# One batch's start-up in a fused decoder layer: new order of two stores, of the late value pieces, and another engine for seven key splits

### What is the reference?

```python
q = x @ Wq.T + bq
k = context @ Wk.T + bk
v = context @ Wv.T + bv
q = q.reshape(B, T, H, d).transpose(0, 2, 1, 3)      # H = 16 heads, d = 16
...
scores = jnp.einsum('bhtd,bhcd->bhtc', q, k) / jnp.sqrt(jnp.asarray(d, x.dtype))
attn = jax.nn.softmax(scores, axis=-1)
out = jnp.einsum('bhtc,bhcd->bhtd', attn, v)
out = out.transpose(0, 2, 1, 3).reshape(B, T, D)
return out @ Wo.T + bo
```

### What does the change do?

In the prologue the value pieces that are left (five) follow each six maxima items from the start, instead of each eight after the first twelve. SyncE issues the loads of group 0's keys ahead of the store of the queries, and the loads of group 1 ahead of the store of key half 1. GpSimd instead of VectorE splits the seven pieces of key half 1 in the first batch.

```diff
@@ prologue_items
     todo, late = maxima_items(0), v[SC - V_IN_K:]
-    out, todo = out + todo[:12], todo[12:]
-    for item in late:
-        out, todo = out + [item] + todo[:8], todo[8:]
-    assert not todo
+    while todo:
+        out += todo[:6] + late[:1]
+        todo, late = todo[6:], late[1:]
     return out + [("shift", 0)]
@@ sync
             spill_k(0, 0)
+            load_group(0, 0, "k")
             spill_q(0)
-            load_group(0, 0, "k")
             load_group(0, 0, "q")
+            load_group(0, 1)
             spill_k(0, 1)
-            load_group(0, 1)
             load_group(0, 2)
             load_group(0, 3)
@@ gpsimd
             pool.wait_ge(consts, 16 * NCONST)
+            pool.wait_ge(split_done, split_no(0, "k", 1, 0))
+            for item in k_pieces(1):
+                split_k(pool, nc.gpsimd, 0, item[1], item[2], done(LEADER, item))
             pool.wait_ge(drained_a, done(LEADER, ("v", V_ORDER[-1])))
@@ vector
-                elif item[0] == "k":
+                elif item[0] == "k" and item[1] == 0:
                     split_k(dve, nc.vector, 0, item[1], item[2], NTH[n])
```

### What did one profiled run look like?

One profiled execution on the slowest core, in us unless ns is written; L12 is line 12 of the kernel. 1 busy time (PEld: TensorE's weight loads), 2 busy tenths in 40 slices (PEclk: granted clock), 3 DMA queues, 4 the chain that ended last, 5 costly groups with the idle time before them and its releaser, 6 DMA issues. The chain is left out here.

```text
span 1871.3 us, 38670 instructions
## 1 busy us (share of the span) xinstructions
PE 1738.7 (93%) x13810; PEld 1044.8 (56%) x13810; DVE 1440.4 (77%) x2987; ACT 1193.1 (64%) x2503; POOL 536.5 (29%) x640
## 2 busy tenths in 40 slices
PE   6888857899999999999999999999999998789999
PEld 5777745456546645645654664564565332457875
DVE  5888876788888898888888889888888893374355
ACT  4333321378778777887877887787788777525531
POOL 2101100523133153233314315222331000045675
PEclk9999986699999999999999999999999998699999
DMA  6000009306333530830633363074063200335564
GB/s 204 2 2 1 2 6 194 75 1 130 71 72 95 106 72 31 160 76 6 129 72 72 87 114 71 25 159 80 10 127 78 32 1 1 126 120 152 175 192 129
DMA packets 67436, 152.29 MB, mean 81 GB/s; under 512 B 12384, under 2 KB 39008, under 8 KB 67104
## 3 DMA queue, kind: packets, MB, share of 16 engines
q1 hardware_dynamic: 60432, 131.20, 30.6%
q0 software_dynamic: 6816, 18.62, 3.7%
HBM read 95.82 MB, written 53.23 MB: 80 GB/s over the span
## 5 line engine op out<-in xcount | busy, mean ns | idle before, releaser
L1486 DVE TENSOR_REDUCE x_mx<-x_ps 128x1 f32<-128x512 f32 x1536 | 957.9, 682 | 156.9 <-PE x_ps L1097 112.2
L1381 ACT ACTIVATE x_probs<-x_ps 128x512 f32<-128x512 f32 (+1 forms) x1664 | 873.5, 600 | 281.1 <-PE x_ps L1241 280.9
L1241 PE MATMUL x_ps<-x_qst,x_kst 50*128 50x512 f32 (+1 forms) x1664 | 620.2, 445 | 23.2 <-ACT x_probs L1381 22.7
L1223 PE MATMUL x_ps<-x_probs,x_vst 128*17 128x512 f32 (+1 forms) x3328 | 445.4, 608 | 6.7 <-ACT x_ou L1358 4.8
L1241 PEld LDWEIGHTS x_ps<-x_qst,x_kst 50*128 50x128 f32 (+1 forms) x1664 | 276.0, 183 | 111.9 <-ACT x_probs L1381 100.0
L1097 PE MATMUL x_ps<-x_kst,x_qst 48*128 48x512 f32 x826 | 316.8, 416 | 1.6
L1175 PE MATMUL x_ps<-x_kst,x_qst 48*128 48x512 f32 x710 | 270.7, 477 | 16.2 <-DMA x_qst<-q_parts 9.4
L1175 PEld LDWEIGHTS x_ps<-x_kst,x_qst 48*128 48x128 f32 x710 | 118.7, 196 | 180.8 <-DVE x_mx L1486 134.5
L1097 PEld LDWEIGHTS x_ps<-x_kst,x_qst 48*128 48x128 f32 x826 | 153.8, 186 | 11.4 <-DVE x_mx L1486 10.4
L2024 POOL DMA_INDIRECT f_xt<-rows_x,f_ids x78 | 78.3, 1004 | 240.2 <-DVE f_ids L2201 202.1
L1415 POOL TENSOR_TENSOR x_vst<-x_kp,x_bv 128x320 f32<-128x320 f32 x32 | 27.9, 872 | 389.7 <-ACT x_kp L1332 361.2
(11 more groups left out here) (254 smaller groups left out, 2829.9 us busy)
## 6 DMA issues: line engine op xcount, KB each, us to landing
x_kst<-k_parts SPq DMA_DIRECT2D x192, 200.1 KB, 9.2
k_parts<-x_kp SPq DMA_DIRECT2D x16, 1601.0 KB, 5.5
x_kp<-in_ctxT SPq DMA_DIRECT2D x8, 1601.0 KB, 7.8
x_qst<-q_parts SPq DMA_DIRECT2D x192, 64.0 KB, 6.1
sorted_y<-f_yt SPq DMA_DIRECT2D x26, 384.0 KB
q_parts<-x_qp SPq DMA_DIRECT2D x8, 1024.0 KB, 4.4
x_all<-in_x SPq DMA_DIRECT2D x8, 512.0 KB, 3.9
rows_x<-f_xn SPq DMA_DIRECT2D x8, 512.0 KB, 7.9
```

Of the source, the lines that this page charges most:

```text
L1223: m = pe.matmul(ps[32 * j:32 * j + HD + 1, PV, :], vst[g][0:w, q, j, :], probs[0:w, slot, :], start=q == 0, stop=q == SC - 1)
L1241: pe.matmul(ps[0:w, n % S_BANKS, :], kst[g][rows, pair, c * P:c * P + w], qst[g][rows, pair, :], start=True, stop=True).then_inc(s_filled, 1)
L1381: nc.scalar.activation(probs[0:w, s % (2 * GH), :], ps[0:w, s % S_BANKS, :], ACT.Exp, scale=HD ** -0.5).then_inc(exp_done, 1)
L1486: nc.vector.tensor_reduce(out=mx[:, 2 * pair + half, t, i:i + 1], in_=o, axis=AX.X, op=ALU.max).then_inc(drained_v, 1)
```

### How long did it take before?

| | |
|---|---|
| median of three runs | 1873.1 us |
| the profiled execution, and its span | 1873.1 us, 1871.3 us |
| TensorE, VectorE, ScalarE, GpSimd busy | 93%, 77%, 64%, 29% |
| mean granted TensorE clock | 0.964 of full |
| prologue of the cross-attention (first context rounding to first exponentiated scores) | 269.9 to 346.2 us |
| TensorE busy in 290:300, 300:310, 340:350 | 5.09, 5.11, 4.37 us of 10 |
| granted clock in 300:360 | 0.50 |
| GpSimd busy in 270:330 | 0.00 |

### What happened to the run time?

The edit cost 0.88% of the run time.

The kernel with the change took 1890.1 us (median of 20 runs), the kernel before 1873.0 us (20 runs). The ratio is 1.0088, 95% interval 1.0061 to 1.0115: slower, by 11.4 to 21.5 us.

What follows compares the result with a forecast made beforehand. The prologue was taken as a chain of DMA transfers, maxima and a small load; a stall of about 10 us, then 31 us of work, ends it near 358 instead of 346. Plus 12 us gives 1885 us, range 1867 to 1896.

Steps and rivals of the forecast that it cites:

- VectorE's relief buys nothing: Prologue: VectorE waited 11.20 us ahead of the maxima, so taking the seven splits from it gains nothing.
- The query store behind group 0's key loads: Prologue, SyncE's queue: behind 1.2 MB of key loads (8.5 us) the query store lands near 301, group 0's query loads near 306.
- The store of key half 1 behind group 1's loads: Prologue, SyncE's queue: issued near 310 behind 1.6 MB of loads (11 us), it lands near 322; before, landed at 309.40.
- Where TensorE stops: Prologue: first late value piece after six maxima; with four banks TensorE stops three maxima later, near 312, for about 10 us.
- The start of the maxima: Prologue: maxima start 1 to 2 us later, after query loads near 306; eight value pieces wait until 301 and fit before.
- the forecast of 12 us for the prologue: Prologue: after the stall 43 items and four pieces take 31 us; it ends near 358 instead of 346.
- The main loop is only shifted: Main loop: takes as long as before and only starts later, so the kernel gains 12 us, to 1885 us.
- The way to a faster kernel that was named: Prologue: stores overlap loads, no TensorE stall, clock high; saves 4, 4 and 5 us: 1860 us; over 1% faster: chance 0.05.

### Why was the prediction right, and where it was off?

Times of the kernel after are given less 4.03 us where they are set against before: its profiled execution had fallen back by so much ahead of the code that was changed.

**The main cause.** The change makes the kernel slower because the store of key half 1 lands 13.8 us later (323.2 instead of 309.4), and ScalarE can't drain the first value piece that is kept in that store's buffer until it has. ScalarE stood idle for 15.48 us, TensorE for 11.13 us and VectorE for 11.01 us. The stretch from the first key store to the first exponentiated scores shows it, in one trace of each kernel. With the whole change it is 12.67 us above the kernel before. With that store put back alone it was 2.74 us above. With only the place of the five late value pieces moved, and every transfer as late as in the change, it was 2.62 us above. With SyncE's two moves alone in the kernel before it was 10.36 us above, and with all of the change but these two moves 0.30 us below. This prologue accounts for 12.67 of the 17.1 us between the medians; the cause of the rest isn't shown.

**VectorE's relief buys nothing: right.** It was said that VectorE waited ahead of the maxima anyway. After the change it waited 21.71 us there instead of 11.20, and the splits and the pieces' places without the new order of transfers left the prologue as it was (0.30 us shorter; ratio of the whole times 1.0011, interval 0.9965 to 1.0057). The two were not run apart.

**The query store behind group 0's key loads: right.** It was to land near 301 and landed at 301.3 (305.37 less 4.03); group 0's key loads, 1.2 MB at 142 GB/s, and the 4.3 us that a query store takes elsewhere make that. **The store of key half 1 behind group 1's loads: right.** Issue near 310 and landing near 322 were said; 310.6 and 323.2 were measured. The Trainium skill, DMA: Bandwidth & Descriptors, section "Queues, rings and completion order", says that on each DMA engine descriptors are consumed in ring order, and that the semaphore is raised only after that engine's earlier writes. The trace agrees: a key half's store of 1.6 MB was seen complete 5.5 us after its issue with nothing ahead (half 0), and 12.7 us after it behind group 1's loads (half 1).

**Where TensorE stops: right, the length slightly low.** It was to stop after six maxima items, the held piece and three more items, when the four banks were used up, and did: VectorE's row before the gap has nine reductions. About 10 us were forecast and 11.13 us measured.

**The start of the maxima: the step that was off.** It was said that group 0's query loads, landing near 306, would set it, and that the eight value pieces waiting for the query store would fit before. They didn't. TensorE had idled 7.65 us for ScalarE, its granted clock was 0.50 when it went on, and the four pieces that were left took from 305.81 to 311.3 (1.28 us each, against 0.71 us in the kernel before, at a clock of 1.00); the first maxima followed at 311.23 with no idle time between. The start came 2.7 us later than before, not 1 to 2. In the whole change that cost nothing, as the stall behind it ends with the store's landing and not a fixed time behind their start: the forecast of 12 us for the prologue held although this term was low. The pieces and the queries then end nearly together: with the key store back, the pieces ended sooner and the maxima waited 0.30 us for the queries.

**"The main loop is only shifted": not settled.** The shift of the prologue, 12.67 us, agrees with the 12 us of the forecast and lies in the measured 11.4 to 21.5 us, but near its lower end; the likeliest measured value is 4 us more. The profiled execution has such time in places with the same instructions, under a lower granted clock (0.66 for 10 us at 527, and longer at 0.50 near the end), and the kernel with the key store back also measured more (8.4 us, interval 2.1 to 15.0) than its 2.74 us of prologue. The first group behind the prologue shows it best. From its load of row maxima to the next it took 42.55 us before, 42.52 with the whole change and 42.55 with all but SyncE's moves, but 49.28 with the key store back, 49.98 with the late pieces moved and 46.38 with SyncE's moves alone; in the first three the granted clock, once back at 1.00, stayed there, while it fell back to 0.50 with the key store back (390 to 400) and with the late pieces moved (380 to 385), and with SyncE's moves alone it was still 0.50 until 380. The longest stall is in the whole change, which has none of it there, so the stall's length alone doesn't set it. Whether the prologue's shape does, or these were chance, no run here decides.

**The way to a faster kernel that was named** needed the stores to overlap the loads. They didn't: the query store took 10.5 us from issue to landing behind the key loads and 4.3 us elsewhere, and the core moved 139 GB/s, the rate of the loads, in the first half of that time (295 to 300) and 240 GB/s only in the second.

### What carries over to other kernels?

When a store is moved behind a load, look for what reuses the store's source buffer: that wait isn't in the line that is moved, and here it was ScalarE's, while SyncE's queue went on. An issue order is two delays and not one: the transfer waits behind the bytes ahead of it, and the issue itself waits behind every semaphore that the queue's engine waits for ahead of it (here the key store could go out once GpSimd had ended its splits at 302.0, and went out at 314.6, both in the trace after). A piece that is woven in early to fill gaps must be ready early as well, since with few banks used in turn it stops the line a few items later (here three, with four banks).

### What was not expected?

- With only the late pieces moved, the small load of the row maxima (four pieces of 4 KB), issued at 340.80, released TensorE only at 346.66, 6.50 us after TensorE's last work. The large loads ahead of it had started late and were still moving 128 GB/s at 344. In the kernel before, with 10 GB/s under way, it was 4.29 us. The same showed with the key store back: 5.61 us, with 94 to 135 GB/s still moving between 348 and 354.
- VectorE's split of 128 x 256 took two operations of 0.43 us, GpSimd's 0.61 and 0.73 us, and the seven pieces 9.7 us (292.35 to 302.04) instead of 6.0 us (288.15 to 294.17). None of it lengthened the prologue, since the store behind the splits waited for the loads ahead of it in either case.
- With the whole change TensorE's granted clock fell to 0.66 in a stretch in which it was busy 9.27 of 10 us and in which the kernel before, busy 9.04, kept 1.00.
